# Projection in 64x64 tiles by row halves, and score matmuls in every unit

## The edit

The projection of a quad is done in two row halves, each in 64x64 tiles that accumulate in one bank: `project(q)` does the lower rows of quad q and the upper rows of quad q - 1. The projection has three PSUM banks instead of two, the scores one instead of two. The score matmuls of a unit are issued in one unit (three units later), not those of a superblock together. Keys come two units after their projection rather than one, attention eight units rather than seven. VectorE's order follows.

```diff
--- before.py
+++ after.py
@@ -30,7 +30,8 @@
 KEPT_SLOTS = 20
 HID_SLOTS = 2 * SB_QUADS
 
-DELAY = 7
+DELAY = 8
+HIST_BANKS = 3
 
 SCORE_AT = SB_UNITS + 1
 SCORED_IN = {SB_START[j] + SCORE_AT: j for j in range(LAST - 1)}
@@ -122,15 +123,15 @@
         table_loader = sb("table_loader", [1, 1])
         result = sb("result", [1, 2, HALF])
 
-        hist_ps = psum("hist_ps", [128, 2, 512])
+        hist_ps = psum("hist_ps", [128, HIST_BANKS, 512])
         key_ps = psum("key_ps", [128, 2, 512])
-        score_ps = psum("score_ps", [128, 2, 512])
+        score_ps = psum("score_ps", [128, 512])
         attn_ps = psum("attn_ps", [128, 2, 512])
         w1 = param("w1").rearrange("p (c n) -> p c n", c=3)
 
-        z1 = hist_ps[:, :, 0:HALF]
-        z2, z3, z4 = (score_ps[0:n, j % 2, :].rearrange("p (h n) -> p h n", h=2)
-                      for n, j in ((HID2, LAST - 1), (HID3, LAST - 1), (1, LAST)))
+        z1 = hist_ps[:, 0:2, 0:HALF]
+        z2, z3, z4 = (bank.rearrange("p (h n) -> p h n", h=2)
+                      for bank in (hist_ps[0:HID2, 2, :], hist_ps[0:HID3, 2, :], score_ps[0:1, :]))
 
         def superblock(unit):
             j = sum(start <= unit for start in SB_START) - 1
@@ -141,7 +142,7 @@
 
 
         def key_banks(unit):
-            return hist_ps if unit == UNITS - 1 else key_ps
+            return hist_ps[:, 0:2, :] if unit == UNITS - 1 else key_ps
 
         warmup_cleared = sem("warmup_cleared")
         early_landed = sem("early_landed")
@@ -164,6 +165,7 @@
         query_ready = sem("query_ready")
         cand_product = sem("cand_product")
         cand_ready = sem("cand_ready")
+        lower_done = sem("lower_done")
         hist_ready = sem("hist_ready")
         masked_summed = sem("masked_summed")
         key_ready = sem("key_ready")
@@ -355,7 +357,7 @@
             act.wait_ge(bias_ready, 1)
             act.activation(query[:, :], attn_ps[:, 0, 0:HALF], ACT.Identity, bias=query_bias[:, 0:1]).then_inc(query_ready, 1)
             act.wait_ge(cand_product, 1)
-            act.activation(cand[:, :], score_ps[:, 0, 0:HALF], ACT.Identity, bias=param("bi")).then_inc(cand_ready, 1)
+            act.activation(cand[:, :], score_ps[:, 0:HALF], ACT.Identity, bias=param("bi")).then_inc(cand_ready, 1)
             act.wait_ge(query_ready, 1)
             for unit in range(UNITS):
                 if unit + 1 in SCORED_IN:
@@ -377,8 +379,8 @@
 
         @block.tensor
         def _(pe):
-            def keep_busy(bank=1):
-                pe.matmul(score_ps[:, bank, 0:QCOLS], warmup[:, 0:128], warmup[:, :], start=True, stop=True)
+            def keep_busy():
+                pe.matmul(key_ps[:, 1, 0:QCOLS], warmup[:, 0:128], warmup[:, :], start=True, stop=True)
 
             def queries():
                 for name in ("wk2", "wq2"):
@@ -394,24 +396,35 @@
                                             start=True, stop=True)
                 product.then_inc(query_product, 1)
                 for h in range(2):
-                    product = pe.matmul(score_ps[64 * h:64 * h + 64, 0, 0:HALF], param("wi"),
+                    product = pe.matmul(score_ps[64 * h:64 * h + 64, 0:HALF], param("wi"),
                                         candT[:, h, :, :].rearrange("f g v -> f (g v)"), start=True, stop=True)
                 product.then_inc(cand_product, 1)
 
-            def project(g):
-                unit, at = divmod(g, 2)
-                slot = unit % LOAD_SLOTS
-                if g == 0:
-                    pe.wait_ge(first_quad_landed, 16)
-                elif at == 0 or g == 1:
-                    pe.wait_ge(batch_landed[slot], 16 * (unit // LOAD_SLOTS + 1))
-
-                wait(pe, masked_summed, 2 * (g - 1))
-                for h in range(2):
-                    product = pe.matmul(hist_ps[64 * h:64 * h + 64, g % 2, 0:QCOLS], param("wi"),
-                                        history[:, slot, h, 2 * at:2 * at + 2, :].rearrange("f p s -> f (p s)"),
-                                        start=True, stop=True)
-                product.then_inc(hist_ready, 1)
+            def project(q):
+
+                if q < QUADS:
+                    unit, at = divmod(q, 2)
+                    if q == 0:
+                        pe.wait_ge(first_quad_landed, 16)
+                    elif at == 0 or q == 1:
+                        pe.wait_ge(batch_landed[unit % LOAD_SLOTS], 16 * (unit // LOAD_SLOTS + 1))
+
+                    wait(pe, masked_summed, 2 * (q - HIST_BANKS + 1))
+                    for h in range(2):
+                        product = half_product(q, h, 0)
+                    product.then_inc(lower_done, 1)
+                if q > 0:
+                    pe.wait_ge(lower_done, q)
+                    for h in range(2):
+                        product = half_product(q - 1, h, 1)
+                    product.then_inc(hist_ready, 1)
+
+            def half_product(q, h, upper):
+                unit, at = divmod(q, 2)
+                rows = slice(64 * upper, 64 * upper + 64)
+                return pe.matmul(hist_ps[64 * h:64 * h + 64, q % HIST_BANKS, 0:QCOLS], param("wi", rows),
+                                 history[rows, unit % LOAD_SLOTS, h, 2 * at:2 * at + 2, :].rearrange("f p s -> f (p s)"),
+                                 start=not upper, stop=bool(upper))
 
             def keys(unit):
                 first = 2 * unit % KEPT_SLOTS
@@ -427,17 +440,19 @@
                                             kept[64 * h:64 * h + 64, first:first + 2, h ^ j, :], start=True, stop=True)
                 product.then_inc(key_ready, 1)
 
-            def score(j):
-                start, end = SB_START[j], SB_START[j + 1]
-                pe.wait_ge(relu_done, UNIT_PAIRS * end)
-
-                wait(pe, max_ready, j - 1)
-                for k in range(end - start):
-                    for c in range(4):
-                        quad = (2 * (start + k) + c // 2) % HID_SLOTS
-                        product = pe.matmul(score_ps[32 * c:32 * c + 32, j % 2, 0:SEQ], wv_rows[:, c % 2, k, :],
-                                            hidden[:, quad, c % 2, :], start=(k == 0), stop=(start + k == end - 1))
-                product.then_inc(scored, 1)
+            def score(unit):
+                j, k = superblock(unit)
+                last = unit + 1 == SB_START[j + 1]
+                pe.wait_ge(relu_done, UNIT_PAIRS * (unit + 1))
+
+                if k == 0:
+                    wait(pe, max_ready, j)
+                for c in range(4):
+                    quad = (2 * unit + c // 2) % HID_SLOTS
+                    product = pe.matmul(score_ps[32 * c:32 * c + 32, 0:SEQ], wv_rows[:, c % 2, k, :],
+                                        hidden[:, quad, c % 2, :], start=(k == 0), stop=last)
+                if last:
+                    product.then_inc(scored, 1)
 
             def spread_attn(unit):
                 j, k = superblock(unit)
@@ -483,7 +498,7 @@
                 if stage == 2:
                     pe.wait_ge(x1_ready, n + 1)
 
-                    pe.wait_ge(max_ready, LAST)
+                    pe.wait_ge(masked_summed, 2 * QUADS)
                     pe.matmul(z2[:, :, pairs], param("w2"), x1[:, :, pairs], start=True, stop=True).then_inc(z2_ready, 1)
                 if stage == 3:
                     pe.wait_ge(x2_ready, n + 1)
@@ -509,28 +524,30 @@
                 if unit == 0:
                     for _ in range(GAP_WARMUPS):
                         keep_busy()
+                if unit >= 3:
+                    if unit == 3:
+                        pe.wait_ge(wv_ready, 1)
+                        pe.wait_ge(cand_ready, 1)
+                        pe.wait_ge(query_ready, 1)
+                    score(unit - 3)
+                if unit >= 2:
+                    keys(unit - 2)
                 project(2 * unit + 1)
                 if unit == 0:
                     queries()
-                if unit in SCORED_IN:
-                    if unit == SCORE_AT:
-                        pe.wait_ge(wv_ready, 1)
-                        pe.wait_ge(cand_ready, 1)
-                    score(SCORED_IN[unit])
                 if unit >= DELAY:
                     if unit == DELAY:
                         pe.wait_ge(spread_made, 1)
-                        pe.wait_ge(query_ready, 1)
                     spread_attn(unit - DELAY)
-                if unit >= 1:
-                    keys(unit - 1)
-
             first = UNITS - DELAY
-            score(LAST - 1)
+            project(QUADS)
+            score(UNITS - 3)
+            keys(UNITS - 2)
             keys(UNITS - 1)
             spread_attn(first)
             spread_attn(first + 1)
-            score(LAST)
+            score(UNITS - 2)
+            score(UNITS - 1)
             spread_attn(first + 2)
             mlp_stage(0, 0)
             spread_attn(first + 3)
@@ -540,6 +557,7 @@
             mlp_stage(1, 0)
             spread_attn(first + 5)
             spread_attn(first + 6)
```

(32 more changed lines are left out.)

## What the kernel has to compute

```python
cand = candidate_features @ Wi + bi            # 512 x 64
hist = history_features @ Wi + bi              # 512 x 200 x 64
hidden = relu((cand @ Wq)[:, None, :] + hist @ Wk)
scores = where(seq < length, hidden @ Wv, -1e9)
interest = einsum('bs,bse->be', softmax(scores), hist)
avg = sum(hist * (seq < length)) / length
x = concatenate([interest, cand, avg])         # then three layers with batch norm and relu, and a sigmoid
```

## Where the time went without the edit

| | us |
|---|---|
| median of 3 runs | 210.33 (209.76 to 211.14) |
| span of the profiled execution | 207.3 |
| TensorE busy, whole span | 199.0 (96%) |
| VectorE busy, whole span | 175.0 (84%) |
| ScalarE busy, whole span | 105.7 (51%) |
| TensorE / VectorE / ScalarE busy in the 40 us from 60 to 100 | 40.00 / 37.25 / 21.03 |
| TensorE / VectorE busy in 180 to 195 us (the tail) | 13.65 / 14.37 |
| `attended_sum` products on VectorE, 64 units | 75.2 |

### Profiler output for the unedited kernel

How to read it: one execution, slowest core, us unless ns; L and a number is a source line. 1 busy time by engine, 2 the same in 40 slices (tenths; PEclk the granted TensorE clock), 3 DMA queues, 4 the chain that set the end, 5 groups by cost and what they waited for, 6 DMA issues and landing times.

```text
span 207.3 us, 6381 instructions
## 1 busy us (share of the span) xinstructions
PE 199.0 (96%) x2124; PEld 76.1 (37%) x2124; DVE 175.0 (84%) x1083; ACT 105.7 (51%) x304; POOL 69.1 (33%) x124
## 2 busy tenths in 40 slices
PE   7999999999999999999999999999999999999763
PEld 3422333343433434343434334333434334343431
DVE  1458588989899898989899898989898998999970
ACT  2245355535465455555365553555454654546733
POOL 7910331816060422406060513315060604224710
PEclk9999999999999999999999999999999999999996
DMA  6999999797969798897979797987969795000000
GB/s 178 412 426 410 414 421 408 261 352 237 323 228 332 246 313 293 260 348 236 317 255 328 219 335 256 309 315 245 340 227 322 234 345 209 0 2 3 3 0 0
DMA packets 10225, 53.72 MB, mean 259 GB/s; under 512 B 1105, under 2 KB 2001, under 8 KB 10194
## 3 DMA queue, kind: packets, MB, share of 16 engines
q1 hardware_dynamic: 9906, 52.95, 71.6%
q10 hardware_dynamic: 288, 0.37, 0.6%
HBM read 53.32 MB, written 0.00 MB: 257 GB/s over the span
## 4 chain that ended last, share of the span: by engine, by line
PE 94%; ACT 2%; DVE 2%; issue 1%; ACTq 0%; DVEq 0%
PE hist_ps L411 46%; PE key_ps L426 22%; PE score_ps L438 12%; PE attn_ps L456 8%; PE score_ps L381 2%; ACT hidden L319 1%; DVE scratch L571 1%; PE hist_ps L469 1%; PE score_ps L487 1%; PE score_ps L495 1%; ACT x L335 1%; PE hist_ps L480 1%; ACT result L347 0%; DVE kept L558 0%; PE key_ps L456 0%
## 5 line engine op out<-in xcount | busy, mean ns | idle before, releaser
L319 ACT ACTIVATE hidden<-key_ps,query 128x200 f32<-128x200 f32 x252 | 87.1, 428 | 54.0 <-PE key_ps L426 53.8
L558 DVE SCALAR_TENSOR_TENSOR kept<-item,lens,hist_ps 128x200 f32<-128x200 f32 x256 | 92.7, 416 | 9.7 <-PE hist_ps L411 9.7
L411 PE MATMUL hist_ps<-history,params 128*64 128x400 f32 x512 | 100.3, 512 | 0.1
L571 DVE CUSTOM_DVE_ANT_0 scratch<-attn_ps,kept 128x200 f32<-128x200 f32 x244 | 75.2, 358 | 0.2 <-PE attn_ps L456 0.2
L426 PE MATMUL key_ps<-kept,params 64*64 64x400 f32 x504 | 54.8, 506 | 0.5 <-DVE kept L558 0.2
L411 PEld LDWEIGHTS hist_ps<-history,params 128*64 128x64 f32 x512 | 31.0, 136 | 64.4 <-issue 62.5
L264 POOL TENSOR_SCALAR attn<-weights,inv_sum 128x200 f32<-128x200 f32 x17 | 7.4, 435 | 121.3 <-DVE inv_sum L586 121.3
L438 PE MATMUL score_ps<-hidden,wv_rows 128*32 128x200 f32 x512 | 25.2, 336 | 1.3 <-ACT hidden L319 1.2
L327 ACT ACTIVATE weights<-scores,neg_max 128x200 f32<-128x200 f32 x17 | 7.9, 462 | 33.0 <-DVE neg_max L580 33.0
L456 PE MATMUL attn_ps<-parts,spread 64*64 64x200 bf16 x488 | 22.3, 258 | 0.0
L438 PEld LDWEIGHTS score_ps<-hidden,wv_rows 128*32 128x32 f32 x512 | 15.0, 109 | 16.1 <-ACT hidden L319 11.1
(11 more groups left out here) (67 smaller groups left out, 55.8 us busy)
## 6 DMA issues: line engine op xcount, KB each, us to landing
history<-history_dram SPq DMA_DIRECT2D x63, 800.0 KB, 5.2
history<-history_dram SPq DMA_DIRECT2D x2, 400.0 KB, 4.7
candT<-candidates_dram SPq DMA_DIRECT2D x1, 256.0 KB, 5.5
params<-parameters_dram SPq DMA_DIRECT2D x1, 248.5 KB, 12.4
params<-parameters_dram ACTq DMA_DIRECT2D x1, 226.5 KB, 2.6
lens_raw<-lengths_dram ACTq DMA_DIRECT2D x1, 136.5 KB, 3.7
probability<-result SPq DMA_DIRECT2D x1, 2.0 KB
```

Source lines behind the costliest of these rows:

```text
L319: act.activation(hidden[:, g % HID_SLOTS, v, :], banks[:, v, at * SEQ:(at + 1) * SEQ], ACT.Relu, bias=query[:, 2 * g + v:2 * g + v + 1]).t ...
L411: product = pe.matmul(hist_ps[64 * h:64 * h + 64, g % 2, 0:QCOLS], param("wi"), history[:, slot, h, 2 * at:2 * at + 2, :].rearrange("f p s ...
L558: dve.scalar_tensor_tensor(out=kept[:, g % KEPT_SLOTS, u, :], in0=item[:, :], scalar=pair_len[:, col:col + 1], in1=hist_ps[:, g % 2, u * S ...
L571: dve.tensor_tensor_reduce(scratch[:, at, v, :], banks[:, at, v * SEQ:(v + 1) * SEQ], kept[:, q % KEPT_SLOTS, v, :], 1.0, 0.0, ALU.mult, A ...
```

## On the chip

Slower: a run takes 6.2% more time than it did.

| | before | after |
|---|---|---|
| runs compared, us | 210.2 | 223.7 |
| ratio, with its 95% interval | | 1.062 (1.056 to 1.067) |
| span of the profiled execution, us | 207.3 | 221.8 |
| start of the second unit's projection, us | 9.55 | 9.90 |
| from there to the start of the last unit's projection, 62 units | 177.60 | 186.32 |

The runs of the changed kernel fell on two levels, 223.7 and 228.1 us; the lower one is compared and was profiled. Of the 14.5 us that the span grew, the loop has 8.7, the tail 5.4 and the start 0.35. The medians differ by 13.5 us, a little less.

The account below looks back on a forecast made before the run. The prediction took TensorE, by how densely its matmuls follow each other, to bound the loop. From 210.3 us it took -0.5 for the stream, +1.2 for the tail and +1 for the stall: 212 us, range 205 to 218.

Parts of the forecast that it names:

- The stream: TensorE's loop: single scores cost as many tile-shape changes as halves save; unit 2.89 us, total change -2 to +1 us.
- The stall: Once per superblock, maximum and exponent ahead of relus delay the score 0.1 to 0.3 us; 0 to 5 total, 1.5 likely.
- The tail: After the loop: the delay of eight leaves one more unit of attended sums on VectorE, adding 1.2 us.
- The strongest way to the other side: TensorE's loop: 64x64 streams overlap without steps, score entry hidden; unit 2.75 us, kernel 204 us; faster by over 1%: 0.33.

## Looking back

### Why the prediction was wrong

The forecast was 212 us with 205 to 218; the kernel took 223.7. The main cause of the measured loss is that the new order puts more work and more waits in line behind each other. Once per superblock TensorE stalls for 0.42 us, since VectorE's maximum and ScalarE's exponent stand ahead of the relus that the next score needs. And more has to be done one after another once the last unit's projection has begun, so that the tail grew by 5.4 us. The denser stream of TensorE does not pay for this: what the halves save is given back by the single scores and by a wait between the halves. In the profiled spans (207.3 and 221.8 us) the tail has 5.4 us, the stalls once per superblock 14 x 0.42 = 5.9 us, the rest of the loop, the stream above all, 2.8 us, and the start 0.35. The forecast had 1.2, 1, -0.5 and nothing for these four. Its 1 for the stalls was below the 1.5 that its own working called likely, and its -0.5 for the stream stands against 2.89 x 4 = 11.56 us, which by its own rows is no less than the 11.55 before.

- **The stream: right in kind, the term off by 3.3 us.** The forecast said that single scores cost as many changes of tile shape as the halves save, and put a unit at 2.89 us. It measured 2.93, four of them 11.71 us against 11.50 before (the forecast had 11.55 for the latter). The two parts were seen apart. With the projection back to 128 rows and the rest kept, the unit took 3.25 us and the kernel 234.9: the halves save 0.32 us a unit. With the scores back in one stage per superblock and the rest kept, the kernel took 220.5: a stage of four takes 1.66 us with its one way in and out, four single scores take 2.60. A projection of 400 columns takes 0.67 us ahead of a 64x64 group and 0.88 ahead of the 128x32 scores. Of these 0.21 us 0.10 is not the change of shape: the program lets the upper rows of a quad start only when its lower rows are complete, and with only the attention between two projections that comes late. With the keys moved between them the projection ahead of the scores took 0.78 us and the unit 2.82. The forecast took lower and upper rows to fill one step side by side and had no such wait. The Trainium skill says on the page "TensorEngine Tiling (Array Packing)", under Key Properties, that changing the tiling mode drains TensorE; the trace agrees, with 0.11 us at this entry (0.78 against 0.67).

- **The stall was mis-sized; this step failed.** The forecast named the right chain, that maximum and exponent stand ahead of the relus which the next score needs, but gave it 0.1 to 0.3 us and put 1 us into the sum. It is 0.42 us, 14 times over. Its reckoning left 1.74 us between the end of the keys and the score for relus of 1.38 us, a slack of 0.36. In the trace the relus can start only 0.97 us after the start of the keys (103.20 to 104.17), not 0.69, so 1.48 us are left. The slack was 0.10 us, and the hand-over takes 0.05 of it. Maximum and exponent make the relus 0.47 us late (110.50 instead of 110.03), and nearly all of it reaches the score; with a slack of 0.36 it would have been 0.11, by this estimate. They are so late because the maximum waits on VectorE behind the attended sums of the unit: the score before it started at 108.58, the maximum at 109.64. With the exponent behind the relus the unit in question fell from 3.34 to 3.10 us and the kernel from 223.7 to 220.1. The other 0.17 us is TensorE waiting for a projection bank, since the same maximum holds up the masked sums; the forecast had no term for it.

- **The tail was mis-sized by more than a factor of four; this step failed too.** The forecast gave it the length of one more unit of attended sums on VectorE, 1.2 us, and it grew by 5.4. The kernel before with only the delay raised to eight took 212.4 instead of 210.2 us, its tail 2.1 us longer: 1.5 us until the last spread and 0.7 behind it, where TensorE had fallen to 1.2 GHz and one matmul took 1.65 us instead of 0.92. For the other 3.3 us the forecast had no term. By the traces 2.6 of them have come about when the last unit's keys start: in the changed kernel 5.88 us after that unit's projection, in the kernel before 3.31 with either delay. Two runs take a part of these 2.6 away. With the keys one unit behind the projection instead of two it was 4.92 us, and the tail 0.9 us shorter; with the projection in 128 rows, so that no half is left over, it was 5.34. If the two parts add up, 1.1 us until the last unit's keys remain; these and the 0.7 us behind them were not taken apart and stay open.

- **The strongest way to the other side** was a unit of 2.75 us, by overlap without steps at the changes of shape. No run came there in a unit with all its work; the lowest was 2.82 us, with the keys one unit back, and that kernel took 218.1 us.

- **A theory of the aftermath that fell.** The trace of the changed kernel shows score, keys and relus closing in a ring of just 2.93 us (0.48 + 0.90 + 1.38 and the hand-overs, the times from an end on one engine to the start on the next). It is there, but with the keys issued ahead of the scores the ring had 0.5 us of slack and the unit was 2.93 us all the same; the kernel took 231.2 us, as the stall had grown to 0.9. In the changed kernel itself the ring is only 0.05 us behind the stream: the score starts 0.10 us after the last relu ends, and 0.05 us after it in the stalled units, which do wait for it. So both would have to be loosened for a shorter unit.

### What to carry to other kernels

Price the loop in periods from start to start, and ask for each in-order engine what stands ahead of the operation that the critical engine waits for: here a maximum of 0.36 us, itself queued behind other sums, cost 0.42 us each time with the exponent. A lag of one more unit in a software pipeline is paid at the end along the whole chain of the last unit (here 2.1 us for one stage of lag and 5.4 with all of the change), not by the busy time of one engine. When a change has two parts, one that saves changes of tile shape and one that adds them, price each alone: here 0.32 us a unit was won and about 0.24 given back ((2.60 - 1.66) / 4). And a wait of an engine for its own earlier result has a length too: put as much work between the two as the first takes to complete (here 0.10 us a unit was lost with the attention alone between them, and nothing with the keys as well).

### What the runs showed of the hardware

- A spread of attention (eight bf16 64x64 matmuls) steps by 0.17 us from its start to the next group, and a unit is longer by about that where nothing else waits: 2.66 us without it and 2.82 with it, with the keys one unit back. In the kernel before and in the changed kernel it costs the unit nothing, since it falls into a wait that is there anyway. In the changed kernel the units before the first spread take 2.92 us (keys at 24.65 and 27.57) and later ones 2.93; without it the upper rows of the second projection start 0.23 us behind the lower ones instead of 0.06, and that projection takes 1.05 us ahead of the score against 0.88. In the kernel before it is 2.49 us (keys at 16.09 and 18.58) and later 2.49 (106.47 to 108.96); there the early keys wait for VectorE's masked sums (their weight load, at 16.06, stands idle for 0.76 us until a masked sum ends).
- Two row halves of 64x64 tiles run side by side only as far as their waits allow: a step of a projection between groups of the same shape is 0.67 us, as that of the keys, and 128x32 tiles behind the last group wait for the later half. The score starts 0.43 us after the last matmul of the projection has started, whether the halves are level or 0.11 us apart.
- At the end of the changed kernel, with TensorE busy for 1.23 of 3 us, the mean granted clock was 0.84, and then 0.50, and a matmul of 448 columns took 1.65 us where 456 columns took 0.92 us before, nearly all of it at the full level. The kernel before with the delay of eight fell to 0.50 as well, and so with one more unit in the tail it lost 0.7 us on this one matmul.
